# Router of batch 0 fed by a token sum made on TensorE, with a new fixed order of work on the engines

### Which function is being tuned?

```python
K = exp(X @ Wk); V = X @ Wv; Q = sigmoid(X @ Wq)
O = cumsum(K * V) / (cumsum(K) + 1e-6) * Q          # along the tokens
x1 = layernorm(X + O @ Wc)
rw = softmax(x1.mean(tokens) @ Wr + br)             # one row for each batch
w, idx = top_k(rw, 2); w = softmax(w)
y = sum_k w[k] * (gelu(x1 @ W1[idx[k]] + b1[idx[k]]) @ W2[idx[k]] + b2[idx[k]]) + x1
out = layernorm(layernorm(y, 1e-5) * gamma + beta)
```

### What does the change do?

Batch 0's token sum is no longer taken from the transposed x1. TensorE makes it from res1 (the sum before the norm), the negated means and rstd: the sum over tokens of res1 times rstd plus neg_mean times rstd, in four products of one output column; VectorE copies it, and the router product and its logits use a place of their own in bank 3. The first evacuation is then a plain copy. `keep_warm` writes where it is told, and two bridges of products of ones (2 and 3) stand before `sum_tokens` and before the second transpose. b2w gets a second buffer, `fetch(7)` is issued ahead of the first stores, and the order of calls on all engines is new. The core of the diff (the orders of the later batches are cut):

```diff
--- before.py
+++ after.py
@@ -97,7 +97,7 @@
         w2 = [sb(f"w2_{s}", [128, NF, D]) for s in range(R * TOP_K)]
         b2 = [sb(f"b2_{s}", [128, D]) for s in range(R * TOP_K)]
         h_t = [sb(f"h_t{k}", [128, NF, S]) for k in range(TOP_K)]
-        b2w = sb("b2w", [128, D])
+        b2w = [sb(f"b2w{p}", [128, D]) for p in range(2)]
         b2c = [sb(f"b2c{p}", [128, D]) for p in range(2)]
         x1_b2 = [sb(f"x1_b2_{p}", [128, NT, D]) for p in range(R)]
         x1_beta = [sb(f"x1_beta{p}", [128, NT, D]) for p in range(R)]
@@ -128,6 +128,9 @@
         attn_ps = bank[3][:, 0:S]
         x1t_ps = bank[4][:, 0:S]
         logit_ps = bank[4][:, S:S + E]
+
+        first_sum_ps = bank[3][:, S:S + 1]
+        first_logit_ps = bank[3][:, S + E:S + 2 * E]
         h_ps = [bank[0:2], bank[5:7]]
         out_ps = [bank[2], bank[7]]
 
@@ -264,9 +269,9 @@
             fetch(4)
             fetch(5)
             fetch(6)
+            fetch(7)
             store(0)
             store(1)
-            fetch(7)
             store(2)
             store(3)
             store(4)
@@ -307,10 +312,22 @@
             def project_q(g):
                 project(g, 2, q_in_ps, q_tanh_ok)
 
-            def keep_warm(n):
+            def keep_warm(n, to):
 
                 for _ in range(n):
-                    pe.matmul(warm_ps, ones[:, 0:128], ones[:, 0:D], start=True, stop=True)
+                    pe.matmul(to, ones[:, 0:128], ones[:, 0:D], start=True, stop=True)
+
+            def bridge_norm(b, n):
+
+                if b > 0:
+                    pe.wait_ge(logits_ok, b)
+                keep_warm(n, x1t_ps[:, 0:D])
+
+            def bridge_attention(b, n):
+
+                if b > 0:
+                    pe.wait_ge(res1_ok, b)
+                keep_warm(n, attn_ps[:, 0:D])
 
             def attn_out(b):
 
@@ -319,6 +336,8 @@
                     pe.wait_ge(wc_ok, 1)
                 else:
                     pe.wait_ge(res1_ok, b)
+                if b == 1:
+                    pe.wait_ge(logits_ok, 1)
                 for t in range(NT):
                     mm = pe.matmul(attn_ps[:, t * D:(t + 1) * D], o_t[b % R][:, t * 128:(t + 1) * 128], wc_half[:, :],
                                    start=True, stop=True)
@@ -328,16 +347,33 @@
                 pe.wait_ge(x1_ok, b + 1)
                 if b == 0:
                     pe.wait_ge(in_small, 48)
+                elif b == 1:
+                    pe.wait_ge(x1_t_ok, 1)
                 else:
                     pe.wait_ge(logits_ok, b)
                 for t in range(NT):
                     mm = pe.transpose(x1t_ps[:, t * 128:(t + 1) * 128], x1[b % R][:, t, :], ident[:, :])
                 mm.then_inc(x1t_in_ps, 1)
 
+            def sum_tokens():
+
+                pe.wait_ge(neg_mean_ok[0], 1)
+                pe.wait_ge(rstd_ok[0], 1)
+                for t in range(NT):
+                    pe.matmul(first_sum_ps, res1[0][:, t, :], rstd[0][0][:, t:t + 1], start=(t == 0), stop=False)
+                for t in range(NT):
+                    mm = pe.matmul(first_sum_ps, neg_mean[0][0][:, t:t + 1].to_broadcast([128, D]),
+                                   rstd[0][0][:, t:t + 1], start=False, stop=(t == NT - 1))
+                mm.then_inc(first_sum_in_ps, 1)
+
             def router(b):
 
-                pe.wait_ge(x1_t_ok, b + 1)
-                pe.matmul(logit_ps, x1_sum[b % R][:, 0:1].to_broadcast([D, 128]), wr[:, :], start=True,
+                if b == 0:
+                    pe.wait_ge(in_small, 48)
+                    pe.wait_ge(first_sum_ok, 1)
+                else:
+                    pe.wait_ge(x1_t_ok, b + 1)
+                pe.matmul(first_logit_ps if b == 0 else logit_ps, x1_sum[b % R][:, 0:1].to_broadcast([D, 128]), wr[:, :], start=True,
                           stop=True).then_inc(logit_in_ps, 1)
 
             def up(b, k, half):
@@ -386,91 +423,94 @@
                 mm.then_inc(last_out_in_ps[k][t], 1)
 
             pe.wait_ge(const_ok, 1)
-            keep_warm(WARM)
+            keep_warm(WARM, warm_ps)
             project_first(0, 0, k_in_ps)
             project_first(0, 2, q_in_ps)
             project_first(0, 1, v_in_ps)
+            project_first(1, 1, v_in_ps)
             project_first(1, 0, k_in_ps)
             project_first(1, 2, q_in_ps)
             project_q(1)
-            project_first(1, 1, v_in_ps)
+            project_k(1)
             project_v(1)
-            project_k(1)
-            project_k(2)
             attn_out(0)
             project_v(2)
+            project_k(2)
             project_k(3)
+            bridge_attention(1, 2)
+            sum_tokens()
+            router(0)
+            transpose_x1(0)
+            attn_out(1)
             project_v(3)
-            transpose_x1(0)
-            router(0)
             project_q(2)
-            attn_out(1)
             project_q(3)
+            bridge_attention(2, 3)
+            transpose_x1(1)
             attn_out(2)
             up(0, 0, 0)
+            router(1)
             up(0, 0, 1)
-            transpose_x1(1)
             up(0, 1, 0)
-            router(1)
             up(0, 1, 1)
+            down(0, 0)
+            transpose_x1(2)
             attn_out(3)
-            down(0, 0)
-            down(0, 1)
-            transpose_x1(2)
             up(1, 0, 0)
             router(2)
+            up(1, 1, 0)
             up(1, 0, 1)
+            up(1, 1, 1)
+            down(0, 1)
+            transpose_x1(3)
             attn_out(4)
-            up(1, 1, 0)
-            transpose_x1(3)
-            up(1, 1, 1)
...
             up(3, 0, 0)
             up(3, 0, 1)
+            up(3, 1, 0)
+            down(2, 0)
             down(2, 1)
-            up(4, 0, 0)
-            up(3, 1, 0)
             transpose_x1(5)
+            attn_out(6)
             up(3, 1, 1)
             router(5)
-            attn_out(6)
+            up(4, 0, 0)
             down(3, 0)
+            transpose_x1(6)
             attn_out(7)
+            up(4, 1, 0)
+            router(6)
             up(4, 0, 1)
-            up(4, 1, 0)
+            up(4, 1, 1)
             down(3, 1)
-            up(4, 1, 1)
...
@@ -523,8 +563,11 @@
 
             def evacuate_x1t(b):
                 act.wait_ge(x1t_in_ps, b + 1)
-                nc.scalar.activation(x1_t[b % R][:, :], x1t_ps, ACT.Identity,
-                                     accum_out=x1_sum[b % R][:, :]).then_inc(x1_t_ok, 1)
+                if b == 0:
+                    nc.scalar.copy(x1_t[b % R][:, :], x1t_ps).then_inc(x1_t_ok, 1)
+                else:
+                    nc.scalar.activation(x1_t[b % R][:, :], x1t_ps, ACT.Identity,
+                                         accum_out=x1_sum[b % R][:, :]).then_inc(x1_t_ok, 1)
 
...
             exp_k(0)
             tanh_q(0)
             copy_v(0)
+            copy_v(1)
             exp_k(1)
-            exp_k(2)
-            copy_v(1)
-            copy_v(2)
             tanh_q(1)
             tanh_q(2)
+            exp_k(2)
+            copy_v(2)
             exp_k(3)
             norm1(0)
             exp_k(4)
+            load_gelu()
+            copy_v(3)
             evacuate_x1t(0)
-            load_gelu()
             router_tanh8(0)
-            copy_v(3)
+            copy_v(4)
+            norm1(1)
             tanh_q(3)
             tanh_q(4)
-            norm1(1)
-            copy_v(4)
             evacuate_x1t(1)
...
 
+            def copy_sum():
+                dve.wait_ge(first_sum_in_ps, 1)
+                nc.vector.tensor_copy(x1_sum[0][:, :], first_sum_ps).then_inc(first_sum_ok, 1)
+
             def add_br(b):
                 dve.wait_ge(logit_in_ps, b + 1)
                 if b == 0:
                     dve.wait_ge(in_small, 48)
-                nc.vector.scalar_tensor_tensor(out=logits[b % R][:, :], in0=logit_ps, scalar=1.0 / S, in1=br_row,
+                nc.vector.scalar_tensor_tensor(out=logits[b % R][:, :],
+                                               in0=first_logit_ps if b == 0 else logit_ps, scalar=1.0 / S, in1=br_row,
                                                op0=ALU.mult, op1=ALU.add).then_inc(logits_ok, 1)
 
             def sort_logits(b):
...
             invert_keys(0)
             sum_kv(0)
             gate_kv(0)
+            attend(0)
+            sum_kv(1)
             sum_keys(1)
-            attend(0)
-            invert_keys(1)
             add_x(0)
             pair_stats(0, res1[0], 0, res1_ok, 1)
             add_eps(0, 0)
+            gate_kv(1)
             negate_mean(0, 0)
+            invert_keys(1)
+            copy_sum()
             sum_keys(2)
-            invert_keys(2)
-            sum_kv(1)
+            add_br(0)
+            attend(1)
+            sort_logits(0)
             sum_kv(2)
-            add_br(0)
-            sort_logits(0)
             find_experts(0)
-            gate_kv(1)
-            gate_kv(2)
-            attend(1)
-            below_top(0)
-            attend(2)
-            sum_keys(3)
```

(262 more changed lines are left out.)

233 lines of the change are left out of this document (94 added, 139 removed).

### What does the profiler show before the change?

One profiled execution on the slowest core, in us unless ns is written; L12 is line 12 of the kernel. 1 busy time (PEld: TensorE's weight loads), 2 busy tenths in 40 slices (PEclk: granted clock), 3 DMA queues, 4 the chain that ended last, 5 costly groups with the idle time before them and its releaser, 6 DMA issues.

```text
span 91.3 us, 1968 instructions
## 1 busy us (share of the span) xinstructions
PE 80.5 (88%) x492; PEld 69.4 (76%) x492; DVE 72.7 (80%) x276; ACT 61.1 (67%) x162; POOL 42.8 (47%) x77
## 2 busy tenths in 40 slices
PE   4999992589999999999995999999999999998500
PEld 4975530267899888989994899989999989998400
DVE  1049999989999999999999479738485596599991
ACT  0560556756696498359386478587999996999370
POOL 0002178136715472133683007975909749777200
PEclk9999999956999999999999999999999999999997
DMA  1899800048505846944879300881497884030103
GB/s 36 228 365 230 252 13 0 0 112 237 173 0 129 243 154 142 245 139 116 241 233 316 138 4 8 220 251 50 122 277 234 193 231 155 4 114 7 61 0 115
DMA packets 12780, 13.22 MB, mean 145 GB/s; under 512 B 1248, under 2 KB 8288, under 8 KB 12768
## 3 DMA queue, kind: packets, MB, share of 16 engines
q1 hardware_dynamic: 12336, 12.82, 49.2%
q10 hardware_dynamic: 432, 0.26, 0.9%
HBM read 12.03 MB, written 1.05 MB: 143 GB/s over the span
## 4 chain that ended last, share of the span: by engine, by line
DVE 39%; PE 38%; issue 10%; DMA 4%; SPq 4%; ACT 1%; DVEq 0%
PE bank L369 16%; PE bank L354 15%; DVE k_inv L686 9%; DVE kv_sum L690 5%; DMA w1b<-in_w1b 4%; PE bank L313 4%; DVE k_sum L681 3%; DVE stats L721 3%; PE bank L323 2%; DVE o_t L704 2%; DVE res L715 2%; DVE kv_gate L697 2%; DVE last_stats L727 2%; SPq L240 1%; DVE neg_mean L737 1%
## 5 line engine op out<-in xcount | busy, mean ns | idle before, releaser
L354 PE MATMUL bank<-x_t,w1b 128*128 128x256 f32 x128 | 31.7, 384 | 0.9 <-DMA w1b<-in_w1b 0.9
L534 ACT ACTIVATE h_t<-bank,w1b 128x256 f32<-128x256 f32 x64 | 25.8, 474 | 5.3 <-PE bank L369 2.8
L369 PE MATMUL bank<-w,h_t 128*128 128x128 f32 x224 | 26.8, 276 | 0.0
L369 PEld LDWEIGHTS bank<-w,h_t 128*128 128x128 f32 x224 | 26.3, 192 | 0.6 <-issue 0.3
L354 PEld LDWEIGHTS bank<-x_t,w1b 128*128 128x128 f32 x128 | 22.7, 191 | 3.4 <-DMA w1b<-in_w1b 1.1
L1182 POOL TENSOR_TENSOR rstd<-var_eps,neg_half 128x2 f32<-128x2 f32 x22 | 15.9, 728 | 14.3 <-DVE var_eps L732 14.1
L686 DVE RECIPROCAL k_inv<-k_sum 128x256 f32<-128x256 f32 x8 | 14.0, 1747 | 0.0
L1174 POOL TENSOR_TENSOR kv<-k_exp,v_sb 128x256 f32<-128x256 f32 x8 | 5.9, 740 | 13.8 <-ACT v_sb L502 9.9
L1194 POOL TENSOR_TENSOR x_b<-x,b2c 128x256 f32<-128x256 f32 x8 | 6.1, 763 | 9.6 <-DVE b2c L804 9.6
L298 PE MATMUL bank<-xt,wkvqc 128*128 128x512 f32 x18 | 9.5, 649 | 0.0
L514 ACT ACTIVATE x<-res,shift,rstd 128x128 f32<-128x128 f32 x16 | 7.0, 485 | 3.7 <-POOL shift L1188 3.7
(11 more groups left out here) (66 smaller groups left out, 115.7 us busy)
## 6 DMA issues: line engine op xcount, KB each, us to landing
w1b<-in_w1b SPq DMA_DIRECT2D x16, 258.0 KB, 3.2
w<-in_w SPq DMA_DIRECT2D x16, 256.0 KB, 3.6
b<-in_b SPq DMA_DIRECT2D x16, 64.0 KB, 3.4
x_tok<-in_x SPq DMA_DIRECT2D x1, 896.0 KB, 7.5
out<-fin SPq DMA_DIRECT2D x7, 128.0 KB, 1.9
xt<-in_xt SPq DMA_DIRECT2D x3, 256.0 KB, 4.3
xt<-in_xt SPq DMA_DIRECT2D x2, 128.0 KB, 3.2
rows<-in_rows SPq DMA_DIRECT2D x1, 132.0 KB, 5.3
```

The source lines that it names most:

```text
L354: mm = pe.matmul(h_ps[k][half][:, (c % 2) * S:(c % 2 + 1) * S], w1b[s][:, c * D:(c + 1) * D], x1_t[b % R][:, :], start=True, stop=True)
L369: mm = pe.matmul(out_ps[k][:, t * D:(t + 1) * D], h_t[k][:, c, t * 128:(t + 1) * 128], w2[s][:, c, :], start=(c == 0), stop=(c == NF - 1))
L534: a = nc.scalar.activation(h_t[k][:, c, :], h_ps[k][half][:, (c % 2) * S:(c % 2 + 1) * S], ACT.Gelu, bias=w1b[TOP_K * (b % R) + k][:, F + ...
```

### How fast was the old version?

| | |
|---|---|
| time, median of 3 runs | 93.61 us (93.07 to 93.61) |
| the profiled execution's own time | 93.2 us |
| its span in the profile | 91.3 us |
| granted TensorE clock, mean | 0.976 |
| TensorE / VectorE / ScalarE / GpSimd busy | 88% / 80% / 67% / 47% |

### What happened to the run time?

Run time went down by 1.0%.

| | before | after |
|---|---|---|
| time, median of 9 runs | 93.33 us (93.07 to 94.11) | 92.56 us (91.98 to 94.90) |
| ratio after / before | | 0.990 (95% interval 0.986 to 0.994) |
| the profiled execution's own time | 93.2 us | 92.15 us |
| its span | 91.3 us | 90.4 us |
| mean granted TensorE clock | 0.976 | 0.980 |

The ratios in this document leave out executions more than 1.5% above the fastest of their kernel (here those of 93.92 and 94.90 us, with the lowest mean clocks of the nine, 0.962 and 0.961; in experiments 3, 4, 5, 7 and 9 five of ten, one of four, one of five, two of ten and two of nine), so they can differ from the ratio of the medians.

A forecast was written before the change was run, and what follows sets the result against it. TensorE was taken to set the pace from the first transpose on, with a serial tail behind it. Start 1.2, clock 0.3 and holes 0.4 us, less 0.3 us for stalls, gave 93.6 - 1.6 = 92.0 us, range 90.5 to 93.7.

The forecast's parts named there:

- new stalls: Whole kernel: stalls caused by the new static orders of the engines, 0.3 us taken off the gain.
- Start: Until the first up product: batch 0's indices near 16.4 us, first up product near 20.8 instead of 22.00 us, 1.2 us gained.
- Clock: TensorE at 18 to 23 us: bridges and earlier work keep part of the granted clock, 0.3 us added to the gain.
- Holes: TensorE's wait for a weight transfer until 49.32 us, 0.9 us idle: 0.4 us of it counted as gained.
- strongest rival: VectorE serves the router at attention's cost, batches 2 to 4; TensorE waits some 2 us, time 94.0 us; no own chance.
- the stretch behind it (7.3 us): End of the kernel, behind TensorE's long run to about 84 us: a serial tail the change hardly touches.
- the three terms: Gains forecast for start, clock and holes: 1.2 + 0.3 + 0.4 = 1.9 us, before the deduction for stalls.

The follow-up runs named there:

- experiments 3: The changed kernel without the token sum, batch 0's router fed through x1, its transpose and evacuation again; ratio to the kernel before 1.003 (0.998 to 1.009).
- 4: Changed kernel with batch 4's last eps and mean ahead of batch 6's combination, power and shift ahead of batch 7's bias sum: 92.25 us, ratio 0.990.
- 5: The kernel before with products of ones in TensorE's three holes ahead of the second attention product: 92.89 us, ratio 0.990 (0.984 to 0.996).
- 7: The changed kernel without the token sum, with 3 products of ones in each of TensorE's three holes there; ratio to the kernel before 1.004 (1.000 to 1.009).
- 9: The kernel before with 6 products of ones in only the 1.43 us hole before the first transpose: 93.81 us, ratio 1.002 (0.998 to 1.007).

### Why was the prediction right, and where not?

The kernel became 1.0% faster (ratio 0.990, 0.986 to 0.994), 92.56 us where 92.0 us was forecast, in the range of 90.5 to 93.7 us. That range would have held no change at all (93.33 us), so the time being in it says little; the direction and the earlier start held, but the gain was 0.8 us by the medians and 0.9 us by the ratio where 1.6 us was forecast. One term, for new stalls, was too small by 0.7 us, and two others missed by 0.3 us in opposite directions.

**The main cause: batch 0's experts are known 1.0 us earlier, through the token sum, in an order made around it.** The top indices came at 16.29 instead of 17.30 us, and the first up product started at 20.74 instead of 22.00 us. With the token sum alone taken out of the changed kernel, and TensorE's holes filled so that its clock stayed full, the indices came at 16.80 us and the ratio to the kernel before was 1.004 (1.000 to 1.009): all of the gain was gone. So the new order brings one half microsecond of the 1.0 and the token sum the other. In the traces of the kernel before, of the new order without the token sum and of the changed kernel TensorE ended at 85.70, 85.40 and 83.77 us, and the span at 91.3, 92.0 and 90.4 us: the order alone gains 0.3 us on TensorE and pays 1.0 us in the tail (from TensorE's last product to the end of the span), the token sum gives 1.6 us more (1.3 us by the two ratios). Of these 1.6 us 0.5 is the earlier first up product and 0.7 a shorter wait for batch 1's weights (0.23 instead of 0.97 us), whose transfer also happened to be 0.7 us shorter; 0.4 us lies behind it.

**Start, forecast 1.2 us, traced 1.26 us.** The prediction added up VectorE's new order from the old durations (indices near 16.4, up product near 20.8 us). The sum worked since VectorE waited only 0.37 us in that stretch. (The prediction took TensorE to be 99% busy from 23 to 84 us; between 38 and 60 us it was 96%, 21.07 of 22.00 us, the rest being the wait for batch 4's weights.) What it did not weigh was how much the two parts need each other: the new start in front of the old later order took 94.31 us (ratio 1.013), and 94.47 us (1.015) with the clock kept at full; the old start in front of the new later order took 95.80 us (1.026). The start and the later order are one change; neither half gains. The token sum alone in the old order was not run.

**Clock, forecast 0.3 us more.** In the kernel before TensorE ran at 1.2 GHz, half of its full 2.4 GHz, from 18.6 to 22.0 us, behind holes of 1.43, 0.56 and 0.84 us; in the changed kernel's profile it stayed at full until 86.6 us, behind TensorE's last product. The same stretch of the kernel before, and of that kernel with the three holes filled by products of ones (the granted clock is the third number from the end):

```profile
18.50:22.10 3.60, 3.59 (x11) 2.56 (x12) 3.29 (x8) 1.98 (x5) 1.83 (x4) 0.53 0.61 148
```

```profile
18.50:22.10 3.60, 3.19 (x20) 2.28 (x19) 3.53 (x11) 2.00 (x5) 1.43 (x2) 1.00 0.41 96
```

The second row's 20 instructions of TensorE are not more of the kernel's own work: 8 are products of ones and one is the end of an earlier projection, so 11 remain, as in the first row. What the clock does shows in one product: the second attention product (four instructions) took 0.71 instead of 1.14 us. The change's bridges are not the reason for its full clock: without them the ratio was 0.990 as well, at full clock in its profile. Filling the same holes in the kernel before with products of ones gave 0.990 (0.984 to 0.996), or 0.994 with its slowest execution counted in, which would make the half clock worth up to 1 us. The executions of the kernel before speak against it: a fall of 3.4 us takes 0.019 off the mean clock, and the three that kept 0.996 to 0.998 took 93.22, 93.58 and 93.70 us, beside medians of 93.39, 93.16 and 93.68 us of the executions timed together with them. With only the longest hole filled five of nine executions kept the clock, and the ratio was 1.002. So no cost of the half clock is shown in the old kernel, and why filling all three holes gave 0.990 stays open. In the new order without the token sum a full clock left the ratio at 1.004. The 0.3 us forecast for the clock has no place of its own in the traces.

**Holes, forecast 0.4 us, traced 0.7 us.** From the first up product to TensorE's end it is 63.70 us before and 63.03 us after. The wait of 0.93 us for batch 4's weights went, 0.23 us for batch 1's came. The price that the prediction named as its strongest rival, attention late for batches 2 to 4 and TensorE waiting some 2 us there, did not come in the whole change. In the mixed kernels it did: with the new start and the old later order TensorE waited 0.71 us for the fourth attention product (1.20 us with the clock kept full), with the old start and the new later order 1.4 us close to 30 us.

**The step that failed: "the stretch behind it (7.3 us) is a serial tail that the change hardly touches", with 0.3 us for all new stalls.** TensorE's end moved by 1.93 us (1.26 at the start and 0.67 behind it), near the 1.9 us of the three terms, partly by luck: the holes gave 0.3 us more than forecast and the clock its 0.3 us less. But the span moved by only 0.9 us. The stretch from TensorE's last product to the end (the 7.3 us counted from 84.0 us and so took in 1.7 us of TensorE's work) went from 5.60 to 6.63 us: VectorE started the last combination 0.85 us behind TensorE's end (0.10 us before), and 5.8 instead of 5.5 us were left from there.

The new later order does this by itself, not TensorE's earlier end. All five profiled kernels with the old later order have a tail of 5.6 to 5.7 us and a last combination 0.10 us behind TensorE; all five with the new one, leaving aside the one with the tail mended, have 6.6 us and 0.84 or 0.85 us, even the one with the old start, whose TensorE ended 1.7 us later than before. Behind TensorE's end VectorE has 22 instructions (4.5 us) in the new order and 16 or 17 (3.5 us) in the old. 0.4 us is one wait, of 0.75 us at 81.7 to 82.5 us and in all five, for ScalarE to free a buffer of batch 4, whose shift stood on GpSimd behind a bias sum; with those steps put ahead of it the wait was gone and the tail 6.2 us (ratio 0.990, interval 0.979 to 1.001, so shown by the trace and not by the time). The rest is work that the new order leaves to VectorE late. With 1.0 instead of 0.3 us for this term the sum gives 92.7 us, beside the measured 92.56 us.

### What carries over to other kernels?

A new static order changes the tail too, whatever it does for the engine that sets the pace: here the tail was 1.0 us longer in every kernel that had it, but for the one whose tail was mended (0.6 us). Write out the last 10 us of the order as carefully as the first, and look for its waits among buffers freed by the other engines. A static order and the dependency that it was made for are one object; half of such a change tells little, and both halves can lose (here by 1.3% and 2.6%) while the whole gains 1%. One profile shows one execution: before a fall of the clock is given a price, compare the mean clocks and times of all executions. Before products of ones are added as bridges, run the kernel without them; here the ratio was 0.990 with and without them.

### What did the runs show of the hardware?

The fall of the clock is not a property of the program alone. The kernel before had mean clocks from 0.962 to 0.998 in 38 executions. The changed kernel and the one with its start and the old later order have the same instructions on TensorE until batch 0's fourth up half, with holes of 0.34 and 0.33 us in both; in the changed kernel's profile the clock stayed at full, in the other's, whose first attention product came 0.6 us later, it was at half from 16.6 to 20.0 us. Five of the eleven profiles show a fall in the start, each to half. The Trainium skill, TensorE: Matmul & The Clock Gate, section "What's actually happening", says that the clock has just these two states; the traces agree, with no other level than 0.5 and 1.0 in half-microsecond cuts but at the edges. It also says of the change at the start of activity that its time varies between runs, with where a free-running window lies; that the fall varies here too fits this, but no run shows the window.

The start moves by about 1 us between executions of the same instructions: the first attention product began at 9.91, 10.14, 10.51 and 11.09 us in the changed kernel, the one with the tail mended, the one with the old later order and the one without bridges, all with the same instructions ahead of it. A difference of spans under 1 us between two single profiles therefore says little before such an anchor has been compared.
